# Graph network kernel on one core: the node stages ahead of the attention layers as one pipeline over groups of blocks

### Which function is being tuned?

```python
# x: (3125, 128) f32 nodes, 53,125 edges sorted by dst
h = jnp.maximum(_layernorm(x, axis=-1), 0.0)
x = x + _L0_gnn_ref(h, ...)                     # typed attention over the edges -> "x1"
h = jnp.maximum(_layernorm(x, axis=-1), 0.0)    # node stage 1
# _L1_gnn_ref:
h = jax.nn.relu(h @ ip_w1 + ip_b1)              # 128 -> 256: the tile zt
h = layer_norm(h, ip_ln_w, ip_ln_b)             # node stage 2, over 256
h = h @ ip_w2 + ip_b2                           # 256 -> 128: "y"
h = jnp.clip(jax.nn.relu(layer_norm(h, pn_w, pn_b)), -10.0, 10.0)   # finish(0)
tw = ...                                        # edge features, summed by node: sums, by_edge
g  = gat_conv(h, src, dst, tw, g1...) + h       # attention layer 1; per node it needs the mean of tw terms (ncol -> mae)
g  = jax.nn.elu(layer_norm(jnp.clip(g, -10.0, 10.0), n1_w, n1_b))
g2 = gat_conv(g, src, dst, tw, g2...) + g       # attention layer 2
x  = x + jax.nn.elu(layer_norm(jnp.clip(g2, -10.0, 10.0), n2_w, n2_b))
```

### What was edited?

x1, the moments, the first normalising with relu, the product with ip_w1, the second moments, the second normalising and the transposes now run group by group, the second half of group g - 1 interleaved with the first half of group g on every engine. ScalarE takes the square root of each group and does both normalisings (scale and offset, with relu in the first), and reads z straight from PSUM. TensorE adds ip_b1 and ip_b2 itself: ahead of each product, a product of a row of ones with the bias row starts the accumulation. VectorE keeps x1, the moments, the reciprocals and the offsets. The correction of the edge sums is cut into three parts that VectorE does in the first three rounds of the loop, with the copy to by_edge behind the third. In finish(0) ScalarE takes the square root and normalises from PSUM, and VectorE's Newton steps and bias addition are left out there.

```diff
--- before.py
+++ after.py
@@ -64,6 +64,7 @@
     NSUP = T // SUP
     RS = NSUP // 2
     NG = -(-NB // 4)
+    NZ = -(-NB // 2)
     EPS = 1e-5
     OF_ACT = range(3, SUP, 4)
     OF_DVE = [j for j in range(SUP) if j not in OF_ACT]
@@ -281,6 +282,23 @@
 
             return 64 if s < GPS else 0
 
+        MIXED = [(0, 0)] + [p for g in range(1, NG) for p in ((0, g), (1, g - 1))] + [(1, NG - 1)]
+        STATS = [(0, 0), (0, 1)] + [p for g in range(2, NG) for p in ((1, g - 2), (0, g))] + [(1, NG - 2), (1, NG - 1)]
+        TURNS = [p for k, g in MIXED for p in ([(0, g)] if k == 0 else [(1, g), (2, g)])]
+        Z_BANKS = (3, 4)
+
+        def turned_bank(n):
+
+            return bank(n % 3)
+
+        def width(g):
+
+            return min(4, NB - 4 * g) * P
+
+        def z_parts(g):
+
+            return range(2 * g, min(2 * g + 2, NZ))
+
         def ahead(gg, last):
 
             return (gg + 1) % GPS != 0 and not (last and gg >= GPS)
@@ -468,7 +486,7 @@
                     load_v(4 * i + (6 + u), (6 + u) % 4)
 
 
-            sp.wait_ge(S("x1"), 1)
+            sp.wait_ge(S("x1"), NG)
             sp.dma_start(x1_d, nodes[0].rearrange("p b f -> p (b f)")).then_inc(S("x1_out"), 16)
             sp.wait_ge(S("mae1"), 2)
             sp.dma_start(ends_d.rearrange("(q c) h -> q (c h)", c=ROW), by_edge).then_inc(S("ends_out"), 16)
@@ -639,28 +657,26 @@
 
         @block.scalar
         def _(act):
-            def root(k):
-                act.wait_ge(S("var"), k + 1)
-                act.activation(rstd[:, :], rstd[:, :], ACT.Sqrt).then_inc(S("std"), 1)
-
-            def turned(k, dst, scale=None, bias=None):
-
-                for g in range(NG):
-                    n = min(4, NB - 4 * g) * P
-                    act.wait_ge(S("tr"), k * NG + g + 1)
-                    o, i = dst[:, 4 * g * P:4 * g * P + n], bank((k * NG + g) % 2)[:, 0:n]
-                    if scale is None:
-                        act.activation(o, i, ACT.Copy).then_inc(S("tr_sb"), 1)
-                    else:
-                        act.activation(o, i, ACT.Identity, bias=bias, scale=scale).then_inc(S("tr_sb"), 1)
-
+            def root(n, blocks):
+                act.wait_ge(S("var"), n)
+                act.activation(rstd[:, blocks], rstd[:, blocks], ACT.Sqrt).then_inc(S("std"), 1)
+
+            def turned(k, g):
+
+                n = TURNS.index((k, g))
+                dst = (hT, *zT)[k][:, 4 * g * P:4 * g * P + width(g)]
+                act.wait_ge(S("tr"), NG + n + 1)
+                if k == 0:
+                    act.activation(dst, turned_bank(n)[:, 0:width(g)], ACT.Copy).then_inc(S("tr_sb"), 1)
+                else:
+                    act.activation(dst, turned_bank(n)[:, 0:width(g)], ACT.Identity, bias=lncol[:, 1 + k:2 + k], scale=lncol[:, k - 1:k]).then_inc(S("tr_sb"), 1)
 
             act.dma_start(wqkv[:, 0, :, :], A["L0_gnn_W_K"].rearrange("t i o -> i t o")).then_inc(S("k_in"), 16)
             for dst, src in ((wk[:, 0:P], A["L1_gnn_ta_w1"].to_broadcast([P, P])), (wk[:, P:2 * P], spread(A["L1_gnn_ta_b1"])),
                              (smal[:, 8:8 + ET], spread(A["L0_gnn_mu"])),
                              (wqkv[:, 2, :, :], A["L0_gnn_W_V"].rearrange("t i o -> i t o"))):
                 act.dma_start(dst, src).then_inc(S("w_in"), 16)
-            root(0)
+            root(1, slice(0, NB))
             act.wait_ge(S("ln0"), 1)
 
             def take_k(g):
@@ -761,23 +777,49 @@
                 for u in range(4):
                     walk2(4 * i + (6 + u), (6 + u) % 4)
 
-            root(1)
-            turned(1, hT)
-            for g in range(-(-NB // 2)):
-                n = min(2, NB - 2 * g)
-                act.wait_ge(S("z_sb"), g + 1)
-                act.activation(zt[:, 2 * g:2 * g + n, :], zt[:, 2 * g:2 * g + n, :], ACT.Relu).then_inc(S("z_relu"), 1)
-            root(2)
-            turned(2, zT[0], lncol[:, 0:1], lncol[:, 2:3])
-            turned(3, zT[1], lncol[:, 1:2], lncol[:, 3:4])
+            def scaled(k, g):
+
+                n = MIXED.index((k, g))
+                act.wait_ge(S("ln0"), 2 + n)
+                for b in range(4 * g, min(4 * g + 4, NB)):
+                    o, i = (unit[:, b, :], nodes[0][:, b, :]) if k == 0 else (zt[:, b, :], zt[:, b, :])
+                    a = act.activation(o, i, ACT.Identity if k else ACT.Relu, bias=nmr[:, b:b + 1], scale=rstd[:, b:b + 1])
+                a.then_inc(S("tsrc"), 1)
+
+            def node_root(k, g):
+
+                root(2 + STATS.index((k, g)), slice(4 * g, min(4 * g + 4, NB)))
+
+            for g in range(NG + 2):
+                if g < NG:
+                    node_root(0, g)
+                if 1 <= g <= NG:
+                    for p in z_parts(g - 1):
+                        n = min(2, NB - 2 * p) * KV
+                        act.wait_ge(S("z"), p + 1)
+                        act.activation(zt[:, 2 * p:2 * p + n // KV, :].rearrange("p b f -> p (b f)"), bank(Z_BANKS[p % 2])[:, 0:n], ACT.Relu).then_inc(S("z_relu"), 1)
+                if g < NG:
+                    scaled(0, g)
+                if 1 <= g <= NG:
+                    node_root(1, g - 1)
+                if g >= 2:
+                    turned(1, g - 2)
+                    turned(2, g - 2)
+                if g < NG:
+                    turned(0, g)
+                if 1 <= g <= NG:
+                    scaled(1, g - 1)
+
             def finish(k):
 
                 w, bias = vcol[:, 2 * k:2 * k + 1], vcol[:, 2 * k + 1:2 * k + 2]
                 act.wait_ge(S("vcol"), 1)
                 for g in range(NG):
+                    if k == 0:
+                        root(2 + 2 * NG + g, slice(4 * g, min(4 * g + 4, NB)))
                     act.wait_ge(S("nmr"), k * NG + g + 1)
                     for b in range(4 * g, min(4 * g + 4, NB)):
-                        a = act.activation(nodes[1][:, b, :], nodes[1][:, b, :], ACT.Identity, bias=nmr[:, b:b + 1], scale=rstd[:, b:b + 1])
+                        a = act.activation(nodes[1][:, b, :], nodes[1][:, b, :] if k else bank(g)[:, b % 4 * P:b % 4 * P + P], ACT.Identity, bias=nmr[:, b:b + 1], scale=rstd[:, b:b + 1])
                     a.then_inc(S("normed"), 1)
                     act.wait_ge(S("nT"), k * NG + g + 1)
                     n = min(4, NB - 4 * g) * P
@@ -853,17 +895,14 @@
 
         @block.tensor
         def _(pe):
-            def turn(k, came, blocks, groups=range(NG)):
-
-                for g in groups:
-                    n = k * NG + g
-                    pe.wait_ge(S("tsrc"), came + g + 1)
-                    if n >= 2:
-                        pe.wait_ge(S("tr_sb"), n - 1)
-                    nb = min(4, NB - 4 * g)
-                    for j in range(nb):
-                        t = pe.transpose(bank(n % 2)[:, j * P:(j + 1) * P], blocks(4 * g + j), ident[:, :])
-                    t.then_inc(S("tr"), 1)
+            def turn(g):
+
+                pe.wait_ge(S("tsrc"), g + 1)
+                if g >= 2:
+                    pe.wait_ge(S("tr_sb"), g - 1)
+                for j in range(min(4, NB - 4 * g)):
+                    t = pe.transpose(bank(g % 2)[:, j * P:(j + 1) * P], nodes[1][:, 4 * g + j, :], ident[:, :])
+                t.then_inc(S("tr"), 1)
 
             def carry_ends(k, n, tile, back):
 
@@ -880,10 +919,10 @@
                 carry_back(k, n, back)
 
             pe.wait_ge(S("const"), NCONST)
-            turn(0, 0, lambda b: nodes[1][:, b, :], [0])
+            turn(0)
             for g in range(NG):
                 if g + 1 < NG:
-                    turn(0, 0, lambda b: nodes[1][:, b, :], [g + 1])
+                    turn(g + 1)
                 if g == 0:
                     pe.wait_ge(S("k_in"), 16)
                 pe.wait_ge(S("tr_sb"), g + 1)
@@ -1077,27 +1116,48 @@
             carry_back(3, H2, False)
 
 
-            turn(1, NG, lambda b: unit[:, b, :])
-            pe.wait_ge(S("tr_sb"), 2 * NG)
+            def turn_nodes(k, g):
+
+                n = TURNS.index((k, g))
+                pe.wait_ge(S("tsrc"), NG + MIXED.index((min(k, 1), g)) + 1)
+                if n < 3:
+                    pe.wait_ge(S("x1"), n + 1)
+                else:
+                    pe.wait_ge(S("tr_sb"), NG + n - 2)
+                for j in range(min(4, NB - 4 * g)):
+                    b = 4 * g + j
+                    t = pe.transpose(turned_bank(n)[:, j * P:(j + 1) * P], unit[:, b, :] if k == 0 else zt[:, b, (k - 1) * P:k * P], ident[:, :])
+                t.then_inc(S("tr"), 1)
+
             pe.wait_ge(S("ip_in"), 16 * 4)
-            for g in range(-(-NB // 2)):
-                if g >= 2:
-                    pe.wait_ge(S("z_sb"), g - 1)
-                for j in range(min(2, NB - 2 * g)):
-                    b = 2 * g + j
-                    mm = pe.matmul(bank(2 + g % 2)[:, j * KV:(j + 1) * KV], hT[:, b * P:(b + 1) * P], ipw1, start=True, stop=True)
-                mm.then_inc(S("z"), 1)
-            turn(2, 2 * NG, lambda b: zt[:, b, 0:P])
```

(165 more changed lines are left out.)

### Where does the old version spend its time?

The page is one execution under the profiler, slowest core; times in us unless marked ns, Lnnn a source line. Parts: engine busy times, 40 slices in busy tenths (PEclk is TensorE's granted clock), DMA queues, the critical chain, the costliest instruction groups (busy, mean ns, idle before and its releaser), DMA issues.

```text
span 2143.4 us, 33705 instructions
## 1 busy us (share of the span) xinstructions
PE 1481.6 (69%) x9666; PEld 1108.6 (52%) x9667; DVE 1392.9 (65%) x3911; ACT 686.4 (32%) x1017; POOL 1410.1 (66%) x1497
## 2 busy tenths in 40 slices
PE   5978878878886895656740787865656605888654
PEld 2644433434332894555630777754555504777653
DVE  5835434334344988569987677746689877777557
ACT  2323333333333862357731100000477602000004
POOL 1357777777774700477777777777577777777772
PEclk9999989999998996666555999986556557999975
DMA  4986555555557762045552422221355524222211
GB/s 119 366 294 201 171 163 152 167 160 159 167 150 207 261 216 73 8 144 143 142 127 64 145 53 52 54 53 26 94 145 140 146 74 149 77 53 54 54 41 31
DMA packets 155816, 273.10 MB, mean 127 GB/s; under 512 B 31497, under 2 KB 99874, under 8 KB 147135
## 3 DMA queue, kind: packets, MB, share of 16 engines
q1 hardware_dynamic: 100658, 153.38, 22.5%
q0 software_dynamic: 53344, 114.46, 20.1%
q10 hardware_dynamic: 1722, 4.07, 0.8%
HBM read 194.33 MB, written 77.45 MB: 127 GB/s over the span
## 4 chain that ended last, share of the span: by engine, by line
POOL 50%; PE 18%; issue 18%; DMA 7%; DVE 5%; ACT 2%; SPq 1%; POOLq 0%; DVEq 0%; ACTq 0%
POOL ring L629 37%; POOL ring L566 10%; PE ps L1059 5%; DMA ring<-kv_table,idx 2%; DMA v_spill<-ring 2%; PE ps L933 2%; PE ps L1002 1%; PE ps L973 1%; PE ps L962 1%; POOL al L636 1%; PE ps L894 1%; POOL ncol L606 1%; PE ps L1122 1%; PE ps L936 1%; DMA ring<-rate_d 1%
## 5 line engine op out<-in xcount | busy, mean ns | idle before, releaser
L629 POOL DMA_INDIRECT ring<-row_table,srcT x832 | 803.5, 966 | 253.6 <-issue 253.6
L1044 PE MATMUL ps<-ring,wk 128*128 128x128 f32 x3328 | 451.4, 292 | 162.9 <-DVE wk L1921 152.1
L1044 PEld LDWEIGHTS ps<-ring,wk 128*128 128x128 f32 x3328 | 413.0, 200 | 201.1 <-issue 200.3
L566 POOL DMA_INDIRECT ring<-kv_table,idx x416 | 394.4, 948 | 128.8 <-issue 122.4
L1921 DVE TENSOR_SCALAR wk<-iota,relbT 128x256 f32<-128x256 f32 x832 | 276.7, 379 | 154.2 <-PE ps L1044 152.5
L1162 PE MATMUL ps<-A,oh 128*128 128x100 bf16 x2496 | 209.3, 271 | 121.3 <-ACT oh L817 101.5
L1162 PEld LDWEIGHTS ps<-A,oh 128*128 128x128 bf16 x2496 | 189.0, 135 | 141.4 <-issue 108.4
L1681 DVE COPY ring<-ps 8x512 f32<-8x512 f32 x103 | 69.9, 679 | 243.7 <-PE ps L962 243.7
L1847 DVE TENSOR_REDUCE weights<-wk 128x800 f32 (+1 forms) x104 | 163.9, 1576 | 0.1
L1002 PEld LDWEIGHTS ps<-ring 128*128 128x128 f32 x832 | 109.6, 205 | 100.7 <-issue 100.7
L842 ACT ACTIVATE ps<-weights 128x512 f32<-128x512 f32 (+1 forms) x8 | 4.1, 515 | 478.7 <-DVE ring L1910 478.7
(11 more groups left out here) (315 smaller groups left out, 2091.2 us busy)
## 6 DMA issues: line engine op xcount, KB each, us to landing
v_spill<-ring SPq DMA_DIRECT2D x26, 1024.0 KB, 5.7
ring<-v_spill SPq DMA_DIRECT2D x26, 1024.0 KB
src<-lo_d SPq DMA_DIRECT2D x104, 256.0 KB
kv_table<-ring SPq DMA_DIRECT2D x16, 1024.0 KB, 4.5
ring<-row_table,srcT POOLq DMA_INDIRECT x832, 2.5
kv_table<-node SPq DMA_DIRECT2D x8, 1024.0 KB, 5.7
ring<-kv_table,idx POOLq DMA_INDIRECT x440, 5.5
starts_d<-node SPq DMA_DIRECT2D x2, 1664.0 KB
```

The lines of the kernel that those rows point to most:

```text
L566: pool.indirect_dma_start(kv_buf[h][:, j, :], None, kv_table, bass.IndirectOffsetOnAxis(ap=idx[:, h * SUP + j:h * SUP + j + 1], axis=0)).t ...
L629: pool.indirect_dma_start(rows[:, s, j, :], None, row_table[l], bass.IndirectOffsetOnAxis(ap=srcT[:, (half * RS + s) * SUP + j:(half * RS ...
L1044: mm = pe.matmul(acc[:, ds(block * P + half * P, P)], onehot[:, half * P:(half + 1) * P], row, start=False, stop=True, skip_group_check=True)
```

### What were the times without the change?

| | |
|---|---|
| median of 3 runs | 2147.76 us (2144.64 to 2148.29) |
| profiled execution | 2145.13 us, span 2143.4 us |
| busy | PE 1481.6, DVE 1392.9, ACT 686.4, POOL 1410.1 us |
| chain that ended last | POOL 50%, PE 18%, issue 18%, DMA 7%, DVE 5%, ACT 2% |

### What happened to the run time?

Run time went up by 2.8%.

The changed kernel takes 2204.58 us (median of 4 runs, 2199.98 to 2205.96) against 2147.38 us for the kernel before in the same comparison. The ratio is 1.0277, 95% interval 1.0264 to 1.0289: slower by 57 us. The profiled execution has a span of 2204.2 us.

What follows compares the result with a forecast made beforehand. The prediction took the edge sums (by_edge copy, store, 25 gathers), not node work, as the bound. A 7.5 us later start of finish(0) less 4 us given back made +3.5 us: 2151 us, range 2143 to 2161.

Steps and rivals of the forecast that it cites:

- a shift behind it moves the end one for one: After VectorE's 15.5 us wait for ncol, everything passes through finish(0) to GpSimd's gathers, so any shift there moves the end equally.
- the edge sums as the bound: Before finish(0): by_edge copy ending at 841.4 us, an 11.3 us store and 25 gathers bound the kernel, not node work.
- TensorE's passes for z double: Product with ip_w1: four blocks go from 8 passes, 3.78 us, to 16, 7.6 us at half clock, perhaps 5.5.
- z of group 0: Product with ip_w1 for the first group in the new loop: claimed to start near 820 us.
- the price of a pass: TensorE's z and y: 16 passes of z in 7.6, perhaps 5.5 us; y 0.12 us a pass at full clock.
- the rest of the round: New loop: the product waits for relu (0.8), normalising (1.65), a root and three PSUM copies (about 0.8 each), some 5.5 us.
- The copy to by_edge: VectorE, behind the moments of z of group 1: ends near 848.5, 7 us later, so ncol lands near 893.5.
- The first normalising of finish(0): Start of finish(0): about 7.5 us later, with ncol and seven rounds ending near 894 and y no longer ready beforehand.
- finish(0) was to give back 4 us: Rounds of finish(0): from 5.96 us to about 5.5, later 5, bound by TensorE with y; six periods give back 4 us.
- the wait that was removed: In finish(0): ScalarE's 2.05 us wait for VectorE's Newton steps, part of the 5.96 us period, disappears.
- The case in which sustained TensorE work holds the full clock: New loop and finish(0): rounds take 9 us, by_edge comes only 3 us late, finish(0) gives back 7; about 2143 us.

### Why was the prediction wrong?

The main cause of the loss is the form of the added bias products: one row of ones times one row of bias, in turn with products of 128 rows. They stand ahead of z (the product with ip_w1) and of y (the product with ip_w2). The changed kernel took 2204.6 us against 2147.4. With these products given 128 rows (the identity times the bias held in all rows, and as many passes as in the changed kernel) it took 2145.7 us, the time of the kernel before (ratio 1.0003, 0.9993 to 1.0014). Put alone into the old kernel, the 1-row products took it from 2145.2 to 2201.8 us (one run). The pipeline itself is neutral: without any bias product it took 2145.4 us (ratio 0.9997, 0.9987 to 1.0006).

The loss has two parts, both on TensorE.

1. Each change between 1 and 128 rows costs 0.30 us at half clock (1.2 GHz). Pairs of 256-column passes started 1.15 us apart, and 0.85 us apart with 128 rows in both. The weight load of the next form starts only with its own matmul, after the last of the old form:

```profile
820.75 0.50 PEld L1145 LDWEIGHTS ps<-weights,ring 128*128 128x128 f32 x2 [0.65 <-issue]
821.90 0.50 PEld L1144 LDWEIGHTS ps<-weights,ones 1*128 1x128 f32 x2 [0.65 <-issue]
```

These weight loads of the changed kernel start at the very times at which the matmuls of their lines do (820.75 and 821.90), and the loader was idle 0.65 us before each. With 128 rows in both, the loads started 0.43 us before their matmuls at the same clock. There are two changes for each of 25 blocks in z and again in y, 100 x 0.30 = 30 us of TensorE's time, an estimate. The Trainium skill, "TensorE: Matmul & The Clock Gate", section "Step-by-step: what each phase is for", says that weight loads are pulled ahead of running matmuls when the row groups don't conflict or the background weight buffer is the target. The trace agrees for 128-row products one behind the other, 0.43 us a pair at full clock with the loads hidden, and shows that between 1 and 128 rows it doesn't happen.

2. The clock stayed low. With 1-row products in turn TensorE was granted 0.50 to 0.59 of full speed from 819 us on, and 0.50 from 915 to 945 us while recorded as busy throughout; with 128 rows in the same number of passes it was granted 0.91 and 0.81 from 829 to 865 us, and 1.00 from 890 to 915. A pair of 128-row passes of z takes 0.85 us at the one level and 0.43 at the other. By difference some 57 - 30 = 27 us are left for the clock and for waits that moved with it; this too is an estimate, and no run separated the two parts. The Trainium skill, "TensorE: Matmul & The Clock Gate", section "What's actually happening", has the clock follow how busy the array has recently been; here two streams recorded as busy got different clocks. It isn't 1-row passes as such that keep it low. With them grouped by bank, y began at clock 0.50 and rose to 1.00 (912 to 915 us) with a third of its passes 1-row. With the same products in turn, put into the old kernel, y began at 1.00 (913 to 915 us) and fell to 0.50 (917 to 930 us). So in y the order decided. But z, with every second pass 1-row in fours, stayed at 0.50 from 829 to 847 us. Whether the gaps at the changes or the near-empty passes decide was not separated, and no number of bias rows between 1 and 128 was tried.

Point by point:

- That VectorE waited 15.5 us for ncol (the edge sums, gathered back by node) in the kernel before, and that a shift behind it moves the end one for one, was right: the first gather from row_table came 58.6 us later, and the kernel took 57 us more. But the forecast kept the edge sums as the bound, and the wait moved: VectorE now waits 6.7 us for y, and ncol, whose last gather was issued at 893.3 us, was used from 908.3 us on without a wait.
- That TensorE's passes for z double was right, and z of group 0 started at 819.6 us as forecast (near 820). The step that failed is the price of a pass. The forecast took it from 128-row passes (5.5 us a group, 0.12 us a pass of y at full clock); measured were 9.2 us a group and 0.31 us a pass. Rounds of the loop, one group of blocks each, took 14.07 us in place of 11; without the 9.2 us that leaves 4.9 us, where 5.5 was forecast. With 128-row bias products the rounds took 10.21 us. So the term stood on the wrong kind of row, and the rest of the round was sized about right.
- The copy to by_edge ended at 851.8 us, forecast 848.5; it no longer mattered. The first normalising of finish(0) was to come 7.5 us later and came at 919.88 us in place of 893.56, 26.3 us later.
- finish(0) was to give back 4 us through rounds of 5.5 and later 5 us. It cost 29.1 us more, with rounds of 11.65 us as long as y was being made. Without bias products the first three rounds were about as short as forecast (5.33 to 5.56 us; with 128-row bias products the first four took 4.82 to 5.76) and gave back 2.0 us against the kernel before. The next three took 7.5 to 7.6 us, against 5.75 to 5.97 before, and lost 5.05. This is the second step that failed. Taking the Newton steps away put the square root on ScalarE behind the relu and the copy of the groups ahead, and VectorE's clamp behind that root. In the last rounds TensorE then waited 3.07 and 2.98 us for the clamp, against 1.33 before, and did its 3.4 us of products at half clock. The forecast counted the wait that was removed and not the order that replaced it.
- The case in which sustained TensorE work holds the full clock, 2143 us, needed just what the 1-row products prevent. With 128-row bias products the clock did rise, and 2145.7 us was measured.

Where the pipeline's gain went: without bias products y started 3.4 us earlier, but VectorE still waited 11.65 us for ncol, which landed at 885.1 us in place of 886.6, and of the 4.8 us that finish(0) was ahead at its first transposes (890.47 us against 895.26) its longer last rounds left 1.8. The first gather came at 938.0 us, before at 939.8, and in the times of the kernels this does not stand out from the noise.

### What carries over to other kernels?

Price a product by rows of its own form: a product with one row, set in turn with 128-row products, cost 0.30 us at every change at half clock and came with that clock, while the same bias as a 128-row product with the identity cost no time that could be measured here. Taking work off an engine pays only if the wait behind it ends there too; look for the data that is waited for last, here a store and 25 gathers. And where an operation goes to another engine, write down what now stands ahead of it in both queues.

### What did the runs show of the hardware?

- Streams that the trace records as busy throughout can be granted different clocks: 0.50 in the changed kernel with 16 of 89 passes 1-row, in turn with 128-row ones (945 to 968 us); 1.00 with 24 of 123 passes 1-row, grouped by bank (915 to 930 us, busy 14.96 of 15 us); 1.00 with bias products of 128 rows (890 to 900 us).
- A change between 1-row and 128-row products cost 0.30 us at half clock (1.15 against 0.85 us a pair in z) and about 0.19 us at full clock (1.04 against 0.67 us a block of y, two changes).
- f32 products of 128 rows, one behind another with other weights each, take 0.43 us for two passes of 256 columns at full clock and 0.85 us at half.
